# Attention over 4096 tokens: two heads' 64-row matmuls in the two halves of the array, one pair of maxima behind each block of scores, the values multiplied after every second block

## The chip, the cores and the metric

The kernel runs on one core of one Trainium2 chip. The metric is the device time of one execution, in microseconds (us). "PE" is the matmul engine, "PEld" its weight loads, DVE the vector engine, ACT the scalar engine, POOL GpSimd, SP the engine that here only issues DMAs.

## What is computed

Two layers over one activation of 512 channels and 64 x 64 positions. The first layer is group normalisation, three 1x1 projections, attention with a distance in place of the product, an output projection and a residual; the second is group normalisation, a circular convolution over the channels and a residual. The change is in the attention:

```python
AA = jnp.sum(q * q, axis=-1)
qk = jnp.einsum('bid,bjd->bij', q, k)
sim = -(AA[:, :, None] + AA[:, None, :] - 2.0 * qk) * scale
attn = jax.nn.softmax(sim, axis=-1)
out = jnp.einsum('bij,bjd->bid', attn, v)
```

There are 8 heads (b) of 64 channels (d) and 4096 tokens (i, j). `AA[:, :, None]` is the same for a whole row and drops out of the softmax, so a row needs 2 qk - AA of the key, and its own maximum.

## The kernel before

There are three stages: `projections` writes q, k, v and -AA/2 to scratch tensors in HBM, `attention` is the middle and by far the longest, `output_and_convolution` is the rest. The change touches the whole of `attention`, the scratch layout, and the stores at the end of `projections`.

**A tile** is 512 queries of two heads; there are 32 tiles (4 head pairs of 8 query chunks). The keys of a tile are taken in 32 blocks (`jt`) of 128, the blocks in 8 steps of 4. Every engine has its own hand-written program, and semaphores join them.

**Scores.** fp32 accuracy comes from a split of q and k into a high and a low part in fp32r. For one block and one head `score` (line 586) issues two matmuls of 512 columns into one PSUM bank: L590 has 128 rows (k high and k low under each other, against q high twice), L592 has 67 rows (k high against q low, the two parts of -AA/2 against ones, and a row of ones against minus the row maximum). Two heads make four matmuls in a block. `scores` has two slots of two banks, so block jt waits until ACT has read block jt-2. ACT takes the exponential of a whole block at once (L667) into `probs`, which has 8 slots.

**Values.** `times_v` (L600) multiplies the probabilities by v in plain fp32: for each head 64 output rows, head 0 into partitions 0 to 63 and head 1 into 64 to 127 of `p_out`. The trace has two records for each such matmul. PE does it for four blocks in a row, one step behind the scores.

**Maxima.** The row maxima have to be there before a tile starts, so the tile before computes them: `maximum_unit` on PE (L576) multiplies 128 queries by 512 keys with 66 rows, and `maximum_unit` on DVE (L723) reduces the bank to one number a query. There are 64 such units a tile, two banks in `max_ps`, and a unit waits until DVE has read the unit before the last. `UNITS_OF_STEPS` says how many units a step has. The first eight of a step stand one behind each head's two score matmuls; a ninth comes after the values. At the end of the tile `row_maxima` (L732) reduces over the chunks, PE turns the result with the identity (`turn_maxima`, L583), DVE copies it (L738), and ACT's queue writes it as a row into `q_two` by DMA.

**Denominators.** Of the 32 blocks POOL adds up 24 (L830, 23 additions a tile) and DVE 8 (L749, 7 additions); DVE adds the two sums (`sum_denominators`, L756, in step 0 of the next tile), PE sums over the partitions with ones (L608, after step 2), DVE takes the reciprocal in two parts (L765, steps 3 and 4) and multiplies the output (L772, step 5).

In DVE's program a step is: eight reads of maxima, then the additions and whatever else falls into this step.

## Time and profile before

| | us |
|---|---|
| median of 3 runs (3035.06 to 3041.2) | 3035.17 |
| the profiled execution | 3030.03 |
| its span | 3028.2 |

1.8 us of the profiled execution lie outside its span; it is 5.1 us shorter than the median. The span divides into the projections (to about 322 us), the maxima of tile 0 (to 374 us, nothing beside them), 32 tiles of attention (to about 2860 us) and the last stage. The section of rows below is to be read so: the page's first part gives each engine's busy time; the list of groups gives mean durations; the timelines give start and duration of single instructions, from which the distance between two starts can be read. A matmul's duration is its latency, of which much overlaps the next one; only the distance of starts is its cost.

### The profile page before, as it was taken

The page shows a single profiled execution, that of the slowest core. Times are in us where ns is not written, and L with a number is a line of the kernel's source. Part 1 is how long each engine was busy: PE and PEld are TensorE (multiplying, and loading weights), DVE is VectorE, ACT ScalarE, POOL GpSimd, SP SyncE. Part 2 cuts the span into 40 slices and gives each one's busy share as a digit, 9 for nine tenths or more (in the row PEclk, how much of TensorE's full clock was granted, in tenths as well). Part 3 has the DMA queues.
Part 4 walks back from the last instruction along what each step waited for, and adds up shares of the span by engine and source line. Part 5 has one row for each costly group of instructions (what it writes and reads, how often), then busy time and mean ns, then how long its engine had stood idle before and what let it go on. Part 6 is the DMA issues. An engine that isn't in the chain of part 4 may idle for free. (4 is left out here: it accounts for less than half of the span.)

```text
span 3028.2 us, 42885 instructions
## 1 busy us (share of the span) xinstructions
PE 2926.8 (97%) x12324; PEld 1769.6 (58%) x12324; DVE 2223.5 (73%) x2794; ACT 1224.4 (40%) x1338; POOL 2087.0 (69%) x793
## 2 busy tenths in 40 slices
PE   4999799999999999999999999999999999999797
PEld 3888455555555555555555555555555555555385
DVE  5332568887878788878788878788888888886367
ACT  2333134444444444444444444444444444444313
POOL 1111167888888888888888888888888888888603
PEclk9999689999999999999999999999999999999899
DMA  5555710000012200000123000001130000000152
GB/s 209 154 150 152 197 27 15 18 18 18 18 36 81 76 17 17 17 17 17 32 61 100 17 17 17 17 17 28 49 115 17 17 17 17 17 14 4 60 185 111
DMA packets 102616, 165.76 MB, mean 55 GB/s; under 512 B 12130, under 2 KB 29344, under 8 KB 101536
## 3 DMA queue, kind: packets, MB, share of 16 engines
q1 hardware_dynamic: 97440, 156.58, 17.6%
q10 hardware_dynamic: 5120, 8.52, 0.8%
q8 instruction: 24, 0.39, 0.1%
q14 instruction: 32, 0.26, 0.0%
HBM read 105.94 MB, written 58.98 MB: 54 GB/s over the span
## 5 line engine op out<-in xcount | busy, mean ns | idle before, releaser
L830 POOL TENSOR_TENSOR p_den_pool<-p_den_pool,p_probs 128x1024 f32<-128x1024 f32 x704 | 1924.3, 2733 | 381.8 <-ACT p_probs L667 342.5
L723 DVE TENSOR_REDUCE p_row_max<-p_max 128x1 f32<-128x512 f32 x1984 | 1368.3, 691 | 444.1 <-PE p_max L576 425.5
L667 ACT ACTIVATE p_probs<-p_scores 128x1024 f32<-128x1024 f32 x1024 | 1048.7, 1025 | 1409.5 <-PE p_scores L592 1338.8
L600 PE MATMUL p_out<-p_probs,p_v 128*64 128x512 f32 x4096 | 937.3, 600 | 0.0
L590 PE MATMUL p_scores<-p_q_one,p_k_one 128*128 128x512 f32 x2048 | 836.8, 409 | 10.4 <-issue 8.1
L592 PE MATMUL p_scores<-p_q_two,p_k_two 67*128 67x512 f32 x2048 | 815.4, 398 | 0.0
L576 PE MATMUL p_max<-p_k_max,p_q_max 66*128 66x512 f32 x1984 | 805.8, 406 | 3.9 <-DVE p_row_max L723 1.1
L600 PEld LDWEIGHTS p_out<-p_probs,p_v 128*64 128x64 f32 x4096 | 271.6, 137 | 533.6 <-issue 472.4
L590 PEld LDWEIGHTS p_scores<-p_q_one,p_k_one 128*128 128x128 f32 x2048 | 390.4, 191 | 215.3 <-issue 120.9
L576 PEld LDWEIGHTS p_max<-p_k_max,p_q_max 66*128 66x128 f32 x1984 | 375.5, 189 | 208.2 <-issue 100.6
L592 PEld LDWEIGHTS p_scores<-p_q_two,p_k_two 67*128 67x128 f32 x2048 | 391.8, 191 | 80.1
L749 DVE TENSOR_TENSOR p_den_dve<-p_den_dve,p_probs 128x1024 f32<-128x1024 f32 x192 | 278.5, 1451 | 33.7 <-ACT p_probs L667 33.7
L347 POOL TENSOR_TENSOR p_sq_lo<-p_v_and_sq,p_sq_hi 128x512 fp32r<-128x512 f32 x32 | 41.3, 1292 | 232.8 <-ACT p_sq_hi L261 232.8
L830 POOL TENSOR_TENSOR p_den_pool<-p_probs 128x1024 f32<-128x1024 f32 x32 | 75.6, 2362 | 138.4 <-ACT p_probs L667 138.4
L318 DVE SCALAR_TENSOR_TENSOR p_qk_st<-p_acc,p_qk_st 128x512 fp32r<-128x512 f32 x64 | 44.2, 691 | 161.2 <-ACT p_sq_hi L261 130.4
L765 DVE RECIPROCAL p_den_inv<-p_misc 128x256 f32<-128x256 f32 x64 | 111.9, 1749 | 1.2 <-PE p_misc L608 1.2
L380 PE MATMUL p_acc<-p_xn_hi,p_w_hi 128*128 128x512 f32 x256 | 101.5, 397 | 10.2 <-DVE p_xn_lo L306 8.9
L380 PE MATMUL p_acc<-p_xn_hi,p_w_lo 128*128 128x512 f32 x256 | 101.2, 395 | 0.0
L380 PE MATMUL p_acc<-p_xn_lo,p_w_hi 128*128 128x512 f32 x256 | 101.1, 395 | 0.0
L772 DVE TENSOR_TENSOR p_out_norm<-p_out_raw,p_den_inv 128x512 f32<-128x512 f32 x32 | 89.1, 2784 | 0.0
L756 DVE TENSOR_TENSOR p_den_sum<-p_den_dve,p_den_pool 128x1024 f32<-128x1024 f32 x32 | 80.0, 2501 | 12.3 <-POOL p_den_pool L830 12.3
L1085 POOL TENSOR_SCALAR p_o_raw<-p_y,p_mean 128x512 f32<-128x512 f32 x8 | 15.1, 1890 | 103.6 <-DVE p_minus_mean L1040 103.6
(109 smaller groups left out, 1409.4 us busy)
## 6 DMA issues: line engine op xcount, KB each, us to landing
q_scratch<-p_qk_st SPq DMA_DIRECT2D x64, 256.0 KB, 3.3
k_scratch<-p_qk_st SPq DMA_DIRECT2D x64, 256.0 KB, 3.8
p_q_one<-q_scratch SPq DMA_DIRECT2D x128, 128.0 KB, 2.9
p_k_one<-k_scratch SPq DMA_DIRECT2D x64, 256.0 KB
p_x<-x_in SPq DMA_DIRECT2D x8, 1024.0 KB, 12.3
v_scratch<-p_v_and_sq SPq DMA_DIRECT2D x32, 256.0 KB, 3.4
p_q_max<-q_scratch SPq DMA_DIRECT2D x64, 128.0 KB, 2.9
p_k_max<-k_scratch SPq DMA_DIRECT2D x64, 128.0 KB
```

The costliest lines, as they stand in the source:

```text
L380: last = nc.tensor.matmul(acc[:, p % 4, :], stationary, moving, start=(i == 0), stop=(i == 3 * CT - 1))
L576: nc.tensor.matmul(out, q_max[:, slot, h, s * P:(s + 1) * P], k_max[:, h, c * CH:(c + 1) * CH], start=True, stop=True).then_inc(max_ready, 1)
L590: nc.tensor.matmul(scores[:, jt % 2, h, :], k_one[:, h, keys], q_one[:, slot, h, :], start=True, stop=False)
L592: last = nc.tensor.matmul(scores[:, jt % 2, h, :], k_two[:, h, keys], q_two[:, slot, h, :], start=False, stop=True)
L600: last = nc.tensor.matmul(out_ps[h * D:(h + 1) * D, :], v_sb[:, jt, h * D:(h + 1) * D], probs[:, jt % PSLOTS, h, :], start=(jt == 0), stop ...
L667: nc.scalar.activation(probs[:, jt % PSLOTS, :, :], scores[:, jt % 2, :, :], ACT.Exp, scale=0.25).then_inc(probs_ready, 1)
L723: nc.vector.tensor_reduce(row_max[:, 4 * h + s, c:c + 1], max_ps[:, u % 2, :], AX.X, ALU.max).then_inc(max_read, 1)
L749: nc.vector.tensor_tensor(den_dve[:, :, :], before, probs[:, jt % PSLOTS, :, :], ALU.add).then_inc(dve_added, 1)
L756: nc.vector.tensor_tensor(den_sum[:, :, :], den_dve[:, :, :], den_pool[:, slot, :, :], ALU.add).then_inc(den_summed, 1)
L765: nc.vector.reciprocal(den_inv[:, cols], misc_ps[:, cols]).then_inc(den_inverted, 1)
L772: nc.vector.tensor_tensor(out_norm[:, slot, :], out_raw[:, :], den_inv[:, :], ALU.mult).then_inc(normalised, 1)
L830: nc.gpsimd.tensor_tensor(den_pool[:, slot, :, :], before, probs[:, jt % PSLOTS, :, :], ALU.add).then_inc(pool_added, 1)
```

## The change

**Layout.** q, k are stored by head pair, 128 rows high and 128 rows low. Head 0 lies in rows 0 to 63, head 1 in rows 64 to 127, and each matmul of scores or maxima now uses 64 rows, so that those of the two heads stand in the two halves of the array's rows.

**Scores** of a block are four terms (k high and low against q high and low; the fourth is `k_ext` against `q_ext`: the parts of -AA/2 and the row maximum), each for two heads: eight matmuls where there were four.

**Maxima.** `maximum` multiplies 128 keys by 512 queries, 64 rows, for two heads: a pair of matmuls behind the scores of each block, one pair a block, 32 pairs a tile. DVE no longer reduces along the row; it adds the key's own -AA/2 (`aa_col`, one number a partition) and takes the maximum with a running `run_max`, in one SCALAR_TENSOR_TENSOR of 128x512 for each matmul, 64 a tile. At the end of a tile `row_maxima` transposes `run_max` in 32x32 blocks and reduces it; PE turns it, and DVE's `copy_maxima` takes the last reduction out of PSUM. The banks form a ring of three (`RING`), which the denominators and the turned maxima also pass through.

```diff
+        def use_of(c, s, h):
+            u = 8 * ((c - 1) % NCH) + 2 * s + h
+            return u + (u >= DEN_USE) + (u + 1 >= TURN_USE)
...
+            def bank_free(tile, use, start):
+
+                before = use - RING
...
+                    wait(pe, max_read, UNITS * tile + 9 + before - (before > DEN_USE) - (before > TURN_USE))
...
+                for h in range(2):
+                    bank_free(tile, use_of(c, s, h), start)
+                for h in range(2):
+                    maximum(slot, c, s, h, ring[:, use_of(c, s, h) % RING, :]).then_inc(max_ready, 1)
...
+                    for jt in range(STEP):
+                        for term in range(4):
+                            if step == STEPS - 1 and 4 * jt + term == TURN_BEFORE and ahead:
+                                turn_maxima(tile + 1, chunk_ahead=(ahead == 2))
+                            score(tile, slot, STEP * step + jt, term, start)
+                        if maxima:
+                            maximum_pair(tile, 1 - slot if chunk else slot, chunk, jt, start)
+                        if jt % 2 == 0:
+                            continue
...
+                        if step >= 1:
+                            for back in (jt - 1, jt):
+                                times_v(tile, STEP * (step - 1) + back)
...
+                return nc.vector.scalar_tensor_tensor(out=run_max[:, h, :], in0=scored, scalar=own,
+                                                      in1=run_max[:, h, :], op0=ALU.add, op1=ALU.max)
...
+                nc.vector.transpose(run_turned[:, :, :].rearrange("p h n -> p (h n)"),
+                                    run_max[:, :, :].rearrange("p h n -> p (h n)")).then_inc(max_turned, 1)
...
+                nc.vector.tensor_reduce(part_max[:, :],
+                                        run_turned[:, :, :].rearrange("p h (b n) -> p (h b) n", n=32),
+                                        AX.X, ALU.max).then_inc(r_ready, 1)
```

**Values** are multiplied after every second block, two blocks at a time, still four blocks behind.

**DVE and POOL.** DVE's sum of the denominators moves from step 0 to step 1; the reciprocals read an SBUF copy that ACT now makes of the denominators; the multiplication of the output moves from DVE to POOL (`normalise`, after block 26); `probs` has 16 slots, and the blocks are divided between DVE and POOL as before.

```diff
                 for step in range(STEPS):
...
+                    chunk = (step + 1) % NCH
+                    if chunk and ahead:
+                        maxima(tile + 1, chunk)
+                    if step == STEPS - 2 and ahead:
                         row_maxima(tile + 1)
+                    if step == STEPS - 1 and ahead:
+                        if ahead == 2:
+                            maxima(tile + 2, 0, range(0, 2))
                         copy_maxima(tile + 1, after)
+                        if ahead == 2:
+                            maxima(tile + 2, 0, range(2, 4))
...
+                    if step == 1 and not start:
                         sum_denominators(tile - 1, 1 - slot)
                     for jt in range(STEP * step, STEP * (step + 1)):
                         add(tile, jt)
                     if step in (3, 4) and not start:
                         invert(tile - 1, step - 3)
```

**Transfers.** The DMAs for keys and queries are fewer and wider; `aa_col` is loaded by two DMAs a chunk whose elements are single numbers; the projections store one more small tensor (`aa_full`) a chunk, after one more ACT copy of 8x512; the DMA of the maxima's row and the output's store move from ACT's queue to SP's.

On PE, at the end of a step in the middle of a tile (L590 and L592 are scores, L576 maxima, L600 values), before:

```order
L590 MATMUL p_scores<-p_q_one,p_k_one 128x512
L592 MATMUL p_scores<-p_q_two,p_k_two 128x512
L576 MATMUL p_max<-p_k_max,p_q_max 128x512 [waits p2_max_read]
L600 MATMUL p_out<-p_probs,p_v 64x512 [waits p2_probs_ready]
L600 MATMUL p_out<-p_probs,p_v 64x512
L600 MATMUL p_out<-p_probs,p_v 64x512 [waits p2_probs_ready]
L600 MATMUL p_out<-p_probs,p_v 64x512
L600 MATMUL p_out<-p_probs,p_v 64x512 [waits p2_probs_ready]
L600 MATMUL p_out<-p_probs,p_v 64x512
L600 MATMUL p_out<-p_probs,p_v 64x512 [waits p2_probs_ready]
L600 MATMUL p_out<-p_probs,p_v 64x512
L576 MATMUL p_max<-p_k_max,p_q_max 128x512 [waits p2_max_read]
```

and now, one half of a step (L637 scores, L594 maxima, L645 values):

```order
L637 MATMUL p_scores<-p_q_hl,p_k_hl 128x512 x5
L637 MATMUL p_scores<-p_q_ext,p_k_ext 128x512 x2
L594 MATMUL p_ring<-p_q_max,p_k_max 128x512 [waits p2_max_read,p2_km_loaded7]
L594 MATMUL p_ring<-p_q_max,p_k_max 128x512
L637 MATMUL p_scores<-p_q_hl,p_k_hl 128x512 [waits p2_probs_ready]
L637 MATMUL p_scores<-p_q_hl,p_k_hl 128x512 x5
L637 MATMUL p_scores<-p_q_ext,p_k_ext 128x512 x2
L594 MATMUL p_ring<-p_q_max,p_k_max 128x512 [waits p2_max_read]
L594 MATMUL p_ring<-p_q_max,p_k_max 128x512
L645 MATMUL p_out<-p_probs,p_v 64x512 [waits p2_probs_ready]
L645 MATMUL p_out<-p_probs,p_v 64x512
L645 MATMUL p_out<-p_probs,p_v 64x512 [waits p2_probs_ready]
```

A maximum now comes once behind each block, as a pair behind one wait, and four value matmuls stand together instead of eight.

On DVE, from the last reads of maxima of step 1 to the first of step 2, and what stands there at step 6, now (L772 reads a maximum, L827 sums the denominators, L820 adds a block of probabilities):

```order
L827 TENSOR_TENSOR p_den_sum<-p_den_dve,p_den_pool 128x1024 [waits p2_den_ready]
L817 ISA [waits p2_den_summed]
L820 TENSOR_TENSOR p_den_dve<-p_probs 128x1024 [waits p2_dve_added,p2_probs_ready]
...
L794 STREAM_TRANSPOSE p_run_turned<-p_run_max 128x1024 [waits p2_r_ready,p2_max_read]
L796 REGISTER_ALU
L799 TENSOR_REDUCE p_part_max<-p_run_turned 128x32 [waits p2_r_turned,p2_max_turned]
L817 REGISTER_ALU
L818 REGISTER_ALU [waits p2_probs_ready]
L820 TENSOR_TENSOR p_den_dve<-p_den_dve,p_probs 128x1024 [waits p2_dve_added]
```

Before, the sum (L756) stood alone in step 0, where no addition is, and the last reduction of the maxima was L732:

```order
L732 TENSOR_REDUCE p_r_col<-p_row_max 128x8 [waits p2_r_turned,p2_max_read]
L736 REGISTER_ALU
L738 TENSOR_SCALAR p_r_row<-p_misc 8x128 [waits p2_r_loaded1,p2_r_turned]
L746 REGISTER_ALU
L747 REGISTER_ALU [waits p2_probs_ready]
L749 TENSOR_TENSOR p_den_dve<-p_den_dve,p_probs 128x1024 [waits p2_dve_added]
```

The sum has moved in front of an addition, and a transpose and a longer reduction stand in front of another.

## Rows read from the trace of the kernel before

**Rows 1.** The page: busy time, its share of the span, instructions; below, PE's clock by slices.

```profile
PE 2926.8 (97%) x12324; PEld 1769.6 (58%) x12324; DVE 2223.5 (73%) x2794; ACT 1224.4 (40%) x1338; POOL 2087.0 (69%) x793
...
PEclk9999689999999999999999999999999999999899
```

**Rows 2.** Windows: start:end length, busy PE, PEld, DVE, ACT, POOL, clock, DMA, GB/s.

```profile
1410.90:1488.20 77.30, 77.17 (x328) 44.33 (x326) 62.09 (x79) 33.22 (x34) 62.74 (x24) 1.00 0.08 21
```

**Rows 3.** One line's instructions: duration ns min/median/max, start us of the first and last.

```profile
L756 DVE TENSOR_TENSOR p_den_sum<-p_den_dve,p_den_pool x32: 1225/2598/2632, 473.2 to 2855.1; 128x1024 f32<-128x1024 f32 x32
```

**Rows 4.** Groups: line, engine, operation, shapes, count | busy us, mean ns | idle before, releasers.

```profile
L749 DVE TENSOR_TENSOR p_den_dve<-p_den_dve,p_probs 128x1024 f32<-128x1024 f32 x192 | 278.5, 1451 | 33.7 <-ACT p_probs L667 33.7
```

**Rows 5.** Timeline of PE: start us, duration us, instruction; across one step's values.

```profile
1506.59 0.40 PE L592 MATMUL p_scores<-p_q_two,p_k_two 67*128 67x512 f32 x1
1506.83 0.39 PE L576 MATMUL p_max<-p_k_max,p_q_max 66*128 66x512 f32 x1
1507.15 3.65 PE L600 MATMUL p_out<-p_probs,p_v 128*64 128x512 f32 x16
1510.73 0.50 PE L576 MATMUL p_max<-p_k_max,p_q_max 66*128 66x512 f32 x1
1511.08 0.40 PE L590 MATMUL p_scores<-p_q_one,p_k_one 128*128 128x512 f32 x1
```

**Rows 6.** Timeline of PEld within those values: two loads start together each time.

```profile
1508.06 0.14 PEld L600 LDWEIGHTS p_out<-p_probs,p_v 128*64 128x64 f32 x2 [0.29 <-issue]
1508.49 0.14 PEld L600 LDWEIGHTS p_out<-p_probs,p_v 128*64 128x64 f32 x2 [0.29 <-issue]
```

**Rows 7.** Timeline of PE in the channel convolution: 32-row matmuls at rows 0 and 96.

```profile
2988.45 0.39 PE L1144 MATMUL p_acc<-p_o_hi,p_taps_hi 32*128 32x512 f32 x1
2988.45 0.39 PE L1146 MATMUL p_acc<-p_o_hi,p_taps_hi 32*128 32x512 f32 x1
2988.68 0.39 PE L1144 MATMUL p_acc<-p_o_lo,p_taps_hi 32*128 32x512 f32 x1
```

**Rows 8.** Timeline: a maximum on PE and the start of its read on DVE.

```profile
1501.91 0.39 PE L576 MATMUL p_max<-p_k_max,p_q_max 66*128 66x512 f32 x1
...
1502.34 0.69 DVE L723 TENSOR_REDUCE p_row_max<-p_max 128x1 f32<-128x512 f32 x1 [3.52 <-PE p_max L576]
```

**Rows 9.** Timeline of DVE after the maxima of step 5, then PEld's wait for its read.

```profile
1527.15 1.22 DVE L749 TENSOR_TENSOR p_den_dve<-p_den_dve,p_probs 128x1024 f32<-128x1024 f32 x1
1528.28 2.85 DVE L772 TENSOR_TENSOR p_out_norm<-p_out_raw,p_den_inv 128x512 f32<-128x512 f32 x1
1531.06 0.68 DVE L723 TENSOR_REDUCE p_row_max<-p_max 128x1 f32<-128x512 f32 x1
...
1531.79 0.19 PEld L576 LDWEIGHTS p_max<-p_k_max,p_q_max 66*128 66x128 f32 x1 [0.53 <-DVE p_row_max L723]
```

**Rows 10.** POOL's additions and the reciprocals: duration ns min/median/max, first and last start.

```profile
L830 POOL TENSOR_TENSOR p_den_pool<-p_den_pool,p_probs x704: 2355/2398/3450, 394.3 to 2852.3; 128x1024 f32<-128x1024 f32 x176
...
L765 DVE RECIPROCAL p_den_inv<-p_misc x64: 1694/1750/1758, 503.3 to 2859.3; 128x256 f32<-128x256 f32 x64
```

**Rows 11.** Timelines of POOL and ACT in the middle of a tile.

```profile
1485.83 8.25 POOL L830 TENSOR_TENSOR p_den_pool<-p_den_pool,p_probs 128x1024 f32<-128x1024 f32 x3 [2.23 <-ACT p_probs L667]
...
1505.69 1.03 ACT L667 ACTIVATE p_probs<-p_scores 128x1024 f32<-128x1024 f32 x1 [0.37 <-PE p_scores L592]
```

**Rows 12.** Projections: DVE reads PSUM and SBUF while POOL works on two SBUF tensors.

```profile
84.73 0.69 DVE L318 SCALAR_TENSOR_TENSOR p_qk_st<-p_acc,p_qk_st 128x512 fp32r<-128x512 f32 x1 [1.19 <-ACT p_sq_hi L261]
84.88 1.30 POOL L347 TENSOR_TENSOR p_sq_lo<-p_v_and_sq,p_sq_hi 128x512 fp32r<-128x512 f32 x1 [7.42 <-ACT p_sq_hi L261]
```

**Rows 13.** Last stage, DVE: the same operation with a number a partition, two in succession.

```profile
2981.40 0.74 DVE L1046 SCALAR_TENSOR_TENSOR p_o_lo<-p_y,p_mean,p_o_hi 128x512 fp32r<-128x512 f32 x1
...
2982.06 1.78 DVE L1046 SCALAR_TENSOR_TENSOR p_o_lo<-p_y,p_mean,p_o_hi 128x512 fp32r<-128x512 f32 x1
```

**Rows 14.** Maxima of tile 0: a reduction of 128x1024, min/median/max ns.

```profile
L802 DVE TENSOR_REDUCE p_row_max<-p_scores x32: 1214/1222/1227, 333.0 to 372.7; 128x2 f32<-128x1024 f32 x32
```

More of the change, by code:

```diff
@@ L559, in _ @@
+            for s in range(2):
+                sp.wait_ge(out_stored[s], 16 * TILES // 2)
         @block.tensor
@@ L594, in score @@
-                if h == 1:
+                for h in range(2):
+                    rows = slice(h * D, (h + 1) * D)
+                    weight = k_ext[rows, keys] if term == 3 else k_hl[rows, term % 2, keys]
+                    moving = q_ext[rows, slot, :] if term == 3 else q_hl[rows, slot, term // 2, :]
+                    last = nc.tensor.matmul(scores[:, jt % 2, h, :], weight, moving,
+                                            start=(term == 0), stop=(term == 3))
+                if term == 3:
@@ L640, in _ @@
-            for u in range(UNITS):
-                maximum_unit(0, 0, u, scores[:, u // 2 % 2, u % 2, :], start=True)
-            turn_maxima(0, first=True)
+                    chunk = (step + 1) % NCH
+                    maxima = ahead >= (1 if chunk else 2)
+                    for jt in range(STEP):
[7 more added lines that the diff above has]
+                            continue
+                        if step == 0 and not start:
+                            for back in (jt - 1, jt):
+                                times_v(tile - 1, JT - STEP + back)
+                        if step == 1 and jt == 1 and not start:
+                            pe.wait_ge(out_copied, tile)
+                        if step >= 1:
+                            for back in (jt - 1, jt):
+                                times_v(tile, STEP * (step - 1) + back)
@@ new lines, in attend @@
+                    if step == 2 and not start:
+                        denominators(tile - 1, last_tile=(ahead == 0))
+            pe.wait_ge(qm_loaded[0], 16 * QM_DMAS)
+            for c in range(NCH):
+                pe.wait_ge(km_loaded[c], 16 * KM_DMAS)
+                for s in range(4):
+                    i = 4 * c + s
+                    if i >= 2:
+                        pe.wait_ge(first_read, 2 * (i - 1))
+                    for h in range(2):
+                        maximum(0, c, s, h, scores[:, i % 2, h, :]).then_inc(first_ready, 1)
@@ new lines, in maxima @@
+            def maxima(ahead, c, blocks=range(4)):
+                for s in blocks:
+                    for h in range(2):
+                        taken = taken_through(ahead, c, s, h)
+                        dve.wait_ge(max_ready, taken)
+                        if c == 0 and s == 0:
+                            dve.wait_ge(max_turned, ahead)
+                        else:
+                            dve.wait_ge(max_read, taken - 2)
+                        maximum(c, s, h, ring[:, use_of(c, s, h) % RING, :]).then_inc(max_read, 1)
```

431 lines of the change are left out of this document (218 added, 213 removed).

## The prediction

> **What bounds the kernel now.** I read the page's busy times first, then a window of one tile, then single instructions. The page shows PE busy for 97% of the span at the full clock nearly everywhere, DVE for 73% and POOL for 69% [rows 1]. The window of one tile shows the same without the ends: of 77.30 us PE is busy 77.17, DVE 62.09, POOL 62.74, ACT 33.22 [rows 2]. Tiles follow each other every (2855.1 - 473.2)/31 = 76.8 us, by the once-a-tile sum of the denominators [rows 3]. So PE sets the pace, and I check that its instructions add up. Outside the values a matmul costs the distance of starts, 0.23 to 0.24 us [rows 5, 7]; I take 0.235. Values cost 0.43 for each start of two (one a head, 64 columns each) [rows 6], and a tile has 64 such starts. From the maximum ahead of a block of values to the second matmul behind it are 1511.08 - 1506.83 = 4.25 us [rows 5]; two ordinary distances (0.47) and eight starts (3.44) leave 0.34 us, the price of switching to the 64-column form and back. A tile is then 192 x 0.235 = 45.1 (128 scores, 64 maxima), 64 x 0.43 = 27.5, eight switches 2.7, the denominators 2 x 0.43 = 0.9 and about 0.5 for turning the maxima: 76.7 against 76.8. PE waits for almost nothing, and there is a reason: DVE's other work (additions, reciprocals, sum) stands where PE multiplies values for about 3.8 us and asks DVE for nothing.
>
> **The change on PE.** The scores of a block become four pairs where four single matmuls were, its maxima one pair where two singles were. The convolution shows what such a pair costs: the 32-row matmuls L1144 and L1146, at rows 0 and 96 with 128 columns each, start together at 2988.45, and the next pair 0.23 later [rows 7]. For 64 rows at 0 and 64 no row exists; the bounds are 0.235 a pair (side by side) and 0.47 (one after the other), and I take 0.235, the nearest row. A tile then has 160 pairs: 37.6. Values stay 27.5, denominators 0.9, turning takes 0.6 with its own change of form. The switches double, 16 x 0.34 = 5.4. Sum 72.0, so PE alone would give back 4.8 us a tile.
> The Trainium skill, TensorEngine Tiling (Array Packing), Key Properties, says that a change of tiling mode drains TensorE; the 0.34 us of the rows is what that drain costs here, and it is already paid 16 times above.
>
> **The change on DVE: the read of a maximum.** It was a reduction of PSUM, 0.69 us [rows 8]. It becomes an operation on PSUM and one SBUF tensor with one number a partition. Without that number the operation takes 0.69 [rows 12]; with it, on SBUF, 0.74 with the next one starting 0.66 after it [rows 13]. I take 0.74 and 0.66; the other bound is 0.69 and 0.61. While POOL was at work on two SBUF tensors the operation on PSUM and SBUF kept its 0.69 [rows 12], so I let it run free of POOL. The Trainium skill, SBUF — State Buffer, Who interferes with whom, has the rule: one SBUF input does not contend with GpSimd, two do; the trace agrees on both (L318 above, L772 below).
>
> **The change in the order: where DVE's other work fits.** Time counts from the first score of a step. A half of a step is 10 pairs, four starts of values and a switch: 2.35 + 1.72 + 0.34 = 4.41. The first pair of maxima, m0, starts at about 1.04, m1 at 2.21. A read starts 0.43 after its matmul [rows 8], so m0's first bank is read from 1.47 to 2.21. The ring has three banks and a pair needs two free ones, so m1 waits for that read. Before, after such a wait, the weight load came 0.05 after the read's end (1531.06 + 0.68 to 1531.79) and the first matmul then took 0.1 longer [rows 9]. So m1 starts at 2.36 and not 2.21: 0.15 lost, 16 times a tile, 2.4. PE's tile: 74.4, a half step 4.56.
> DVE has read m1 by 1.47 + 4 x 0.66 = 4.11. m2 is readable at 4.56 + 1.47 = 6.03, and nothing stands between them in DVE's program (in step 7 one small copy): 1.92 us of idling. m2 and m3 are read by 8.67; the next step's m0 is readable at 9.12 + 1.47 = 10.59. Everything else of the step stands here, in 1.92 us. What is longer delays the read of the next m0, hence the next m1, which heads PE's queue: behind it stand the values, and behind these the scores. PE stops.
>
> **What stands in that gap.** An addition of two SBUF tensors starts the next operation after 1.13 (1527.15 to 1528.28) [rows 9]; unblocked it lasts 1.22 us, its mean over the kernel is 1.451 [rows 4]. A reciprocal takes 1.75, less 0.08 of overlap [rows 10]. POOL blocks two-SBUF work of DVE: L772, 128x512, took 2.85 instead of 0.69 behind L749, since POOL's next addition had come first [rows 9], and POOL's durations spread from 2.36 to 3.45 [rows 10]. POOL does three additions one after the other a step [rows 11]. The one for the step's third block starts when its exponential (1.03 us [rows 11]) is done: last score 5.4, readable 5.8, POOL from 6.9 to 9.3; the fourth block's follows at once. DVE comes at 8.67 and waits 0.6.
> - Steps 2, 5, 7: 0.6 + 1.13 = 1.7. Fits.
> - Steps 3, 4: with the reciprocal 3.4, over by 1.5 each: 3.0.
> - Step 1: the sum 0.6 + 1.13, then the addition behind POOL's waiting one, 2.2 + 1.13: 5.1, over by 3.2.
> - Step 6: the transpose, the reduction, the addition. The reduction of 128x1024 has a row, 1.22 [rows 14]; the transpose of 128x1024 has none. Bounds are 0.6 (half of it) and 2.4 (twice), I take 1.2. 2.4 + 1.13 = 3.5, over by 1.6. If POOL has it blocked too, 3.8; I keep 1.6 and leave the rest to the range.
> - Step 0: nothing.
>
> Sum 7.8. A tile becomes 74.4 + 7.8 = 82.2, 5.4 more than 76.8; 31 tiles 167.
> The same page on tiling, PSUM Bottleneck, warns that tiling speeds up TensorE but not the reading of PSUM; by the rows too the 64 reads stay and get no shorter.
>
> **What costs nothing or little.** POOL takes over the output's product (0.7 to 1.4 us by size against its 2.4 for 128x1024 [rows 10]): 23 x 2.48 + 1.4 + eight blocked spells of 0.9 = 66 of 82, hidden behind PE. If POOL fell behind, the sum in step 1 would wait; it has a whole step of room. ACT's copy of the denominators (as large as half an exponential) falls into its idle time. The row of maxima now goes through SP's queue behind loads that are long issued; it is copied in the middle of step 7, some 4 us before the fourth term of block 0 wants it. Maxima of tile 0: 2 x 0.66 a pair against (372.7 - 333.0)/31 = 1.28 [rows 14], 1 us; `aa_col`'s loads of single numbers, without a row, 0 to 10 us, taken as 0. The projections' extra copy lies beside PE.
> 3030.03 + 167 + 1 = 3198 for the profiled execution; the median stood 5 us above it: **3203 us**.
>
> **Rivals.**
> A. *Slower by less: POOL is not in the way.* If the additions fall on POOL's gaps as most did before (mean 1.451 against 1.22), the overruns are 0.3, 2 x 0.9 and 1.6, together 3.7: 78.1 a tile, 3030 + 40 + 1 + 5 = 3076.
> B. *Faster: PE's saving arrives.* DVE is needed for 64 x 0.66 + 15 = 57 of the tile's us, so on average there is room. If its rest fits the gaps (the point of decision is 1.92 us a step), the tile is 74.4 and the time 3030 - 74 + 5 = 2961, at best 72.0 and 2886. Against it: DVE's order is fixed, and by the rows 2.8 us stand in steps 3 and 4 even with POOL away. For it: with reads at the lower bound (0.69, 0.61) the loss per pair and the overruns shrink by 1.7 us a tile, which takes A down to 76.4 and to no change, 3025.
> C. *The pairs do not run side by side.* 160 x 0.235 = 37.6 more a tile: above 4200.
> D. *The reads contend with POOL after all,* because of the number a partition. Then DVE's 42 us of reads and POOL's 57 exclude each other: over 100 us a tile, about 3900.
>
> **How the numbers follow.** The forecast (3110 to 3270) gets 0.48; its top is a blocked step 6 and some of the other additions. A (3040 to 3110) gets 0.18, no change 0.04, B 0.24 (a bit over half of it below 2960), C and D 0.03 each. Range 2955 to 3270. A measurement of this kernel can tell 0.2% from no change; slower by more: 0.48 + 0.18 + 0.06 = 0.72, within 0.04, faster 0.24.
>
> **What would show it.** Scores of two heads starting within 0.01 us and 0.235 apart: the PE term. Idle time of PE before the second maximum of steps 2, 4, 5 and 7, ended by DVE's reads, of about 3.2, 1.5, 1.5 and 1.6: the gap. Additions of 1.8 us, and one of 3.4 behind the sum: POOL. DVE idle 1.9 us in the middle of each step. If PE never waits for DVE's reads, B is true; if PE waits 1 us or less, A. The forecast is wrong if the transpose takes far from 1.2 us or if the ring releases m1 earlier than I read it.

## The result, and the profile after it

| | before | after |
|---|---|---|
| median | 3035.9 us (4 runs, 3035.06 to 3041.2) | 3315.06 us (4 runs, 3308.85 to 3317.49) |
| profiled execution, span | 3030.03, 3028.2 us | 3317.11, 3315.3 us |

The ratio is 1.0912, with a 95% interval of 1.0892 to 1.0933. The kernel became 9% slower. The forecast was 3203, with a range that ended at 3270: the direction was right, the size (+168) was too small by 111 us, and the time lies outside the range.

The page of the changed kernel, to be read against [rows 1]:

```profile
PE 2915.4 (88%) x16420; PEld 1560.0 (47%) x16420; DVE 2327.8 (70%) x2825; ACT 1254.2 (38%) x1378; POOL 2084.6 (63%) x829
...
L820 DVE TENSOR_TENSOR p_den_dve<-p_den_dve,p_probs 128x1024 f32<-128x1024 f32 x192 | 370.6, 1930 | 31.3 <-ACT p_probs L732 31.3
...
L820 DVE TENSOR_TENSOR p_den_dve<-p_probs 128x1024 f32<-128x1024 f32 x32 | 97.8, 3056 | 9.8 <-DVE p_den_sum L827 5.2
```

PE's share fell from 97% to 88%, and no engine took its place: the shares of DVE (73% to 70%) and POOL (69% to 63%) fell too. Something makes PE wait that is itself not busy all the time. The additions' mean rose from the 1451 ns of [rows 4] to 1930, and the one behind the sum lasts 3056. The list of all waits names who makes whom wait (engine, line, releaser: us in total, times, longest):

```profile
DVE p_run_max L772 <- PE p_ring L594: 590.1, 386, 4.5
...
PEld p_ring L594 <- DVE p_run_max L772: 341.0, 457, 3.5
...
PE p_ring L594 <- DVE p_run_max L772: 172.7, 102, 3.1
...
PEld p_ring L594 <- DVE p_run_max L771: 114.9, 31, 5.3
```

PE and DVE wait for each other over the ring of maxima: DVE 590 us for PE, PE's weight loads 456 us for DVE. That is the picture of two engines that take turns. Now DVE's timeline over steps 0, 1 and 2 of one tile (start, duration of the group, engine, operation, count, idle time before it):

```profile
1426.01 2.75 DVE L772 SCALAR_TENSOR_TENSOR p_run_max<-p_ring,p_aa_col,p_run_max 128x512 f32<-128x512 f32 x4 [1.81 <-PE p_ring L594]
1430.58 2.75 DVE L772 SCALAR_TENSOR_TENSOR p_run_max<-p_ring,p_aa_col,p_run_max 128x512 f32<-128x512 f32 x4 [1.81 <-PE p_ring L594]
1435.14 2.75 DVE L772 SCALAR_TENSOR_TENSOR p_run_max<-p_ring,p_aa_col,p_run_max 128x512 f32<-128x512 f32 x4 [1.82 <-PE p_ring L594]
1437.81 1.81 DVE L827 TENSOR_TENSOR p_den_sum<-p_den_dve,p_den_pool 128x1024 f32<-128x1024 f32 x1
1439.83 3.12 DVE L820 TENSOR_TENSOR p_den_dve<-p_probs 128x1024 f32<-128x1024 f32 x1 [0.20 <-DVE p_den_sum L827]
1442.87 2.73 DVE L772 SCALAR_TENSOR_TENSOR p_run_max<-p_ring,p_aa_col,p_run_max 128x512 f32<-128x512 f32 x4
```

In the middle of step 1 DVE idles 1.82 us; behind its last read stand the sum and an addition, 5.1 us. The next read starts at 1442.87 and not a step (9.12) behind 1430.58, at 1439.70, and PE's timeline shows what that does:

```profile
1440.20 0.41 PE L637 MATMUL p_scores<-p_q_ext,p_k_ext 64*128 64x512 f32 x2
1443.66 0.50 PE L594 MATMUL p_ring<-p_q_max,p_k_max 64*128 64x512 f32 x2 [3.05 <-DVE p_run_max L772]
```

PE stands still for 3.05 us ahead of the second pair of maxima of step 2. All this was forecast. What was not forecast stands at the end of step 6. First DVE, then POOL, then PE:

```profile
1404.89 1.25 DVE L794 STREAM_TRANSPOSE p_run_turned<-p_run_max 128x1024 f32<-128x1024 f32 x1
1406.17 1.22 DVE L799 TENSOR_REDUCE p_part_max<-p_run_turned 128x32 f32<-128x1024 f32 x1
1407.31 2.81 DVE L820 TENSOR_TENSOR p_den_dve<-p_den_dve,p_probs 128x1024 f32<-128x1024 f32 x1
1410.04 1.40 DVE L771 TENSOR_SCALAR p_run_max<-p_ring,p_aa_col 128x512 f32<-128x512 f32 x2
```

```profile
1406.65 5.68 POOL L904 TENSOR_TENSOR p_den_pool<-p_den_pool,p_probs 128x1024 f32<-128x1024 f32 x2
```

```profile
1407.16 0.41 PE L637 MATMUL p_scores<-p_q_ext,p_k_ext 64*128 64x512 f32 x2
1410.83 0.50 PE L594 MATMUL p_ring<-p_q_max,p_k_max 64*128 64x512 f32 x2 [3.27 <-DVE p_run_max L771]
1411.26 3.60 PE L645 MATMUL p_out<-p_probs,p_v 128*64 128x512 f32 x8
```

DVE's addition comes at 1407.31 while POOL has two additions from 1406.65 on, and lasts 2.81 us instead of 1.22. PE waits 3.27 us. And then the eight value matmuls last 3.60 us, where four starts of 0.43 were 1.72. The windows of these stretches say why (us, busy time and count of each engine, then the granted clock):

```profile
1404.00:1407.57 3.57, 3.56 (x24) 1.76 (x20) 3.50 (x5) 1.17 (x2) 3.57 (x3) 1.00 0.00 0
1407.57:1410.83 3.26, 0.00 (x0) 0.00 (x1) 3.26 (x3) 1.02 (x1) 3.12 (x2) 1.00 0.00 0
1410.83:1414.80 3.97, 3.97 (x12) 0.96 (x12) 1.95 (x3) 0.00 (x0) 1.50 (x1) 0.57 0.00 0
```

PE is full, then stands still for 3.26 us, and behind that the granted clock is 0.57, most of the stretch at the lower of its two levels, 1.2 GHz. Added up from the clock records of the trace, 271 us of the span lie at that level, against 117 before; of those 117 none lies in the tiles, where the kernel before kept the full clock from 408 to 2858 us.

The next tile, step by step, each from its first read of a maximum to the next step's; the rows are steps 7, 0, 1, 2 and, behind the dots, 6 (the clock of steps 3 to 5 is 1.00):

```profile
1495.36:1508.65 13.29, 10.67 (x54) 4.68 (x56) 7.44 (x11) 2.19 (x3) 7.73 (x3) 0.87 0.02 5
1508.65:1518.12 9.47, 9.14 (x58) 4.71 (x56) 5.57 (x8) 4.63 (x6) 3.52 (x3) 1.00 0.39 112
1518.12:1530.41 12.29, 10.01 (x64) 4.94 (x60) 10.27 (x10) 6.08 (x6) 10.17 (x5) 1.00 0.01 2
1530.41:1543.33 12.92, 12.12 (x54) 5.57 (x56) 7.29 (x10) 2.72 (x4) 6.57 (x3) 0.74 0.00 0
...
1573.42:1585.91 12.49, 10.01 (x64) 4.95 (x60) 10.60 (x11) 6.01 (x6) 11.29 (x6) 1.00 0.00 1
```

The half clock comes right behind the two long steps, 1 and 6. Taken in this way over 27 tiles, from the starts of the reads, the means of the kernels are (us; steps 0 to 7, and the whole tile; the forecast's steps hold no stretch at the lower clock):

| | 0 | 1 | 2 | 3 | 4 | 5 | 6 | 7 | tile |
|---|---|---|---|---|---|---|---|---|---|
| forecast | 9.1 | 12.3 | 10.0 | 10.6 | 10.6 | 9.1 | 10.7 | 9.7 | 82.2 |
| after | 9.32 | 12.29 | 11.68 | 10.65 | 10.40 | 9.05 | 12.50 | 11.45 | 87.3 |
| e1, values every fourth | 9.10 | 11.51 | 11.07 | 9.75 | 8.93 | 8.93 | 9.27 | 9.94 | 78.5 |
| e2, sum in step 0 | 9.41 | 9.15 | 10.01 | 10.65 | 10.40 | 9.05 | 12.49 | 12.44 | 83.6 |
| e3, reciprocals mid-step | 9.36 | 12.30 | 11.92 | 9.15 | 9.15 | 9.15 | 12.49 | 12.33 | 85.9 |
| e4, addition of step 6 mid-step | 9.37 | 12.30 | 11.71 | 10.65 | 10.40 | 9.05 | 10.82 | 10.60 | 84.9 |
| e5, e2 to e4 together | 9.51 | 9.16 | 10.00 | 9.15 | 9.15 | 9.15 | 10.82 | 10.63 | 77.6 |
| e6, POOL nearly idle | 9.32 | 9.80 | 10.00 | 10.04 | 9.94 | 9.06 | 10.92 | 10.98 | 80.1 |
| e10, POOL's product after block 22 | 9.32 | 12.30 | 11.55 | 10.65 | 10.40 | 9.05 | 11.94 | 11.52 | 86.7 |
| e7, e1 with the sum in step 0 | 9.15 | 8.98 | 9.84 | 9.75 | 8.93 | 8.93 | 9.27 | 9.96 | 74.8 |

### The profile page after: what moved, and what is told of

Same layout as the page of the kernel before. It is cut to its first block and busy times, and to the rows that moved or that the text cites. A ratio compares the mean times of both kernels' runs of the same rounds, so it can differ in the third digit from the quotient of the medians.

```text
span 3315.3 us, 50911 instructions
## 1 busy us (share of the span) xinstructions
PE 2915.4 (88%) x16420; PEld 1560.0 (47%) x16420; DVE 2327.8 (70%) x2825; ACT 1254.2 (38%) x1378; POOL 2084.6 (63%) x829
## 5 line engine op out<-in xcount | busy, mean ns | idle before, releaser
L772 DVE SCALAR_TENSOR_TENSOR p_run_max<-p_ring,p_aa_col,p_run_max 128x512 f32<-128x512 f32 x1922 | 1322.6, 742 | 591.9 <-PE p_ring L594 590.1
L732 ACT ACTIVATE p_probs<-p_scores 128x1024 f32<-128x1024 f32 x1024 | 1049.2, 1026 | 1620.0 <-PE p_scores L637 1399.5
L645 PE MATMUL p_out<-p_probs,p_v 128*64 128x512 f32 x4096 | 1042.1, 631 | 0.0
L637 PE MATMUL p_scores<-p_q_hl,p_k_hl 64*128 64x512 f32 x6144 | 956.6, 414 | 21.3 <-issue 21.3
L637 PEld LDWEIGHTS p_scores<-p_q_hl,p_k_hl 64*128 64x128 f32 x6144 | 549.7, 188 | 555.6 <-issue 462.0
L594 PE MATMUL p_ring<-p_q_max,p_k_max 64*128 64x512 f32 x1984 | 450.8, 448 | 275.8 <-DVE p_run_max L772 172.7
L645 PEld LDWEIGHTS p_out<-p_probs,p_v 128*64 128x64 f32 x4096 | 255.5, 140 | 439.3 <-issue 400.7
L594 PEld LDWEIGHTS p_ring<-p_q_max,p_k_max 64*128 64x128 f32 x1984 | 194.6, 188 | 486.1 <-DVE p_run_max L772 341.0
L637 PE MATMUL p_scores<-p_q_ext,p_k_ext 64*128 64x512 f32 x2048 | 408.2, 391 | 0.0
L820 DVE TENSOR_TENSOR p_den_dve<-p_den_dve,p_probs 128x1024 f32<-128x1024 f32 x192 | 370.6, 1930 | 31.3 <-ACT p_probs L732 31.3
L637 PEld LDWEIGHTS p_scores<-p_q_ext,p_k_ext 64*128 64x128 f32 x2048 | 197.6, 187 | 43.5
L836 DVE RECIPROCAL p_den_inv<-p_den_raw 128x256 f32<-128x256 f32 x64 | 111.2, 1739 | 2.8 <-ACT p_den_raw L744 2.8
L820 DVE TENSOR_TENSOR p_den_dve<-p_probs 128x1024 f32<-128x1024 f32 x32 | 97.8, 3056 | 9.8 <-DVE p_den_sum L827 5.2
## 6 DMA issues: line engine op xcount, KB each, us to landing
p_x<-x_in SPq DMA_DIRECT2D x8, 1024.0 KB, 12.3
```

The source lines that it names most:

```text
L594: return nc.tensor.matmul(out, k_max[rows, jt * P:(jt + 1) * P], q_max[rows, slot, :], start=True, stop=True)
L637: last = nc.tensor.matmul(scores[:, jt % 2, h, :], weight, moving, start=(term == 0), stop=(term == 3))
L645: last = nc.tensor.matmul(out_ps[h * D:(h + 1) * D, :], v_sb[:, jt, h * D:(h + 1) * D], probs[:, jt % PSLOTS, h, :], start=(jt == 0), stop ...
L732: nc.scalar.activation(probs[:, jt % PSLOTS, :, :], scores[:, jt % 2, :, :], ACT.Exp, scale=0.25).then_inc(probs_ready, 1)
L772: return nc.vector.scalar_tensor_tensor(out=run_max[:, h, :], in0=scored, scalar=own, in1=run_max[:, h, :], op0=ALU.add, op1=ALU.max)
L820: nc.vector.tensor_tensor(den_dve[:, :, :], before, probs[:, jt % PSLOTS, :, :], ALU.add).then_inc(dve_added, 1)
```

## The experiments

The theory to be tested, T, is the forecast's mechanism with what the trace added: DVE's fixed order has to fit its other work behind the last read of a step; what does not fit stops PE, and the longest stops also cost clock. Its rivals: S, the cadence costs by itself, through its changes of form on PE; P, POOL's blocking is the whole cost. The lines are those of the changed kernel. Runs e2, e3 and e6 have one timed execution each.

**e1: the values at every fourth block again.** All else as changed.

```diff
-                        if jt % 2 == 0:
-                            continue
...
-                        if step >= 1:
-                            for back in (jt - 1, jt):
-                                times_v(tile, STEP * (step - 1) + back)
+                    if step >= 1:
+                        for back in range(STEP):
+                            times_v(tile, STEP * (step - 1) + back)
```

> The changed kernel with one thing undone: the values are again multiplied after every fourth block, four blocks at a time; layout, pairs, ring, DVE's order and POOL stay. Theory T (DVE's fixed order: it idles 1.82 us in the middle of each step, and what stands behind its last read has only 1.9 us before PE stops): a step of PE becomes 20 x 0.235 + 8 x 0.43 + 0.34 = 8.5, with 0.46 lost to the ring 8.9; DVE's eight reads then end at 1.5 + 8 x 0.67 = 6.9, the idling in the middle is gone and 3.6 us are free behind them. Overruns remain in step 1 (1.4 to 2.7) and step 6 (1.8): a tile of 76 to 80 instead of 87, time 2985 to 3085. Rival S (the form switches that the cadence doubles are the cost): eight switches fewer, 8 x 0.34 = 2.7 a tile, time about 3230. Rival P (POOL blocking DVE is the cost): little change, since POOL does the same work, about 3250 to 3315.

Measured: 3057.14 us, 1.0054 times the kernel before, interval 1.0032 to 1.0075. So 258 of the 279 us come with the cadence, far more than S gives it, and P had left 3250 or more. DVE is why: its eight reads of a step now follow each other, and what it idled in the middle of a step stands behind them. The additions are even longer than after (a mean of 2322 ns against 1930) and mostly harmless. T also expected 1.8 us too much in step 6; that step is 9.27 against 8.93 of a free one, 0.3 too much. One place is left over, step 1:

```profile
1492.36 2.91 DVE L824 TENSOR_TENSOR p_den_sum<-p_den_dve,p_den_pool 128x1024 f32<-128x1024 f32 x1
1495.47 3.13 DVE L817 TENSOR_TENSOR p_den_dve<-p_probs 128x1024 f32<-128x1024 f32 x1 [0.20 <-DVE p_den_sum L824]
1498.52 2.74 DVE L769 SCALAR_TENSOR_TENSOR p_run_max<-p_ring,p_aa_col,p_run_max 128x512 f32<-128x512 f32 x4
```

Sum and addition take 6.2 us together, step 1 is 11.5 us long, PE stops for 2.3 to 2.5 us, and the clock is halved for 3.4 us behind it in each of the 27 tiles.

**e2: the sum at the end of step 0.** The values stay at every second block.

```diff
-                    if step == 1 and not start:
+                    if step == 0 and not start:
                         sum_denominators(tile - 1, 1 - slot)
```

Here and in e3, e4, e5 and e7 the edit also writes DVE's reads of a step as two halves of four; their order stays.

> The changed kernel with DVE's sum of the denominators moved from the end of step 1 to the end of step 0, where nothing stands. Theory T: step 1 falls from 12.29 us to that of an undisturbed one, 9.13, step 0 stays at 9.13 since the sum takes 1.8; 3.2 us a tile, about 30 tiles, time about 3220. Rival P: the sum and the addition still meet POOL, each waiting for it once: half of that or less, 3270 or more. Rival S: 3315.

Measured: 3209.28 us. T's place for the cost holds, P and S fall. Step 1 gives 3.14 us, as T gave, and step 2, behind it, 1.67 more since its clock now stays up. But step 7 lost 0.99: behind step 6 the clock fell in 25 of 27 tiles where it had fallen in 14. Together 3.7 us a tile. T had neither of these two, and its 3220 came close because they partly cancel.

**e3: the reciprocals between the two halves of the reads of steps 3 and 4.**

```diff
...
+                    if step in (3, 4) and not start:
+                        invert(tile - 1, step - 3)
...
-                    if step in (3, 4) and not start:
-                        invert(tile - 1, step - 3)
```

> The changed kernel with the two reciprocals moved from the end of steps 3 and 4 to the middle of these steps, between the reads of the second and the third pair of maxima. A reciprocal reads one SBUF tensor and is not blocked by POOL. Theory T: it fills the 1.82 us of idling (1.74 us long) and frees 1.66 at the end, so steps 3 and 4 fall from 10.64 and 10.39 to about 9.2: 2.7 us a tile, time about 3235. Rivals P and S: nothing that costs is touched, 3315.

Measured: 3275.72 us, half of what T gave. In the steps themselves T is right: 10.65 and 10.40 become 9.15 and 9.15, which is 2.75 us a tile or 80 us. Step 7 gave 0.88 back and step 2 0.24. The half clock fills 363 us of the span instead of 271, and step 7 has it in every tile. A gain far from the long stops went together with a clock that fell more often behind them; what decides it is not settled here.

**e4: the addition of step 6 between the halves of its reads.**

```diff
...
+                    if step == STEPS - 2:
+                        add(tile, STEP * step)
...
+                    if step != STEPS - 2:
+                        add(tile, STEP * step)
```

> DVE's addition of step 6 moves from behind the transpose and the reduction to between the two halves of the reads of step 6; nothing else changes. Theory T (what DVE has to do behind the last read of a step must fit until PE's next pair; the rest stops PE, and the longest stop also halves PE's clock in the step behind it): step 6 falls from 12.5 us to about 10.2, step 7 from 11.45 to about 9.9, 3.8 us a tile times 31, about 3195 us, and PE's clock is at the half level in about 50 us less of the span. Theory P (the addition is blocked by POOL wherever it stands, and costs the same): 3300 to 3315. Theory S (the cadence costs by its changes of form on PE, whatever DVE does): 3315.

Measured: 3247.49 us. T's direction and its clock (222.6 us at the lower level, 48 less), but 68 us instead of 120. In the middle of the step POOL blocks the addition too:

```profile
1541.60 3.04 DVE L820 TENSOR_TENSOR p_den_dve<-p_den_dve,p_probs 128x1024 f32<-128x1024 f32 x1
1544.56 2.74 DVE L772 SCALAR_TENSOR_TENSOR p_run_max<-p_ring,p_aa_col,p_run_max 128x512 f32<-128x512 f32 x4
```

The next read starts 2.96 us behind the addition's start, 1.1 more than the 1.82 that DVE idles there, and step 6 becomes 10.82 and not 10.2. This much of P is true. Step 7 is 10.60 where T had 9.9; the clock falls in only 2 of the 27 tiles there, and the rest of it is PE's loop (e9 below).

**e6: POOL out of the way.** POOL's additions for the denominators are cut from 512 columns a head to 8, so most of POOL's share of the denominators is left out of the output.

```diff
+            nc.gpsimd.memset(den_pool[:, :, :, :], 0.0)
...
-                nc.gpsimd.tensor_tensor(den_pool[:, slot, :, :], before, probs[:, jt % PSLOTS, :, :],
+                nc.gpsimd.tensor_tensor(den_pool[:, slot, :, 0:8], before, probs[:, jt % PSLOTS, :, 0:8],
```

> The changed kernel with POOL's additions cut to 8 of 512 columns of each head, so that most of POOL's share of the denominators is left out; number and order of the instructions stay. DVE's additions are then hardly ever blocked. Theory T: overruns remain by DVE's own work: step 1 2.3 against 1.9, steps 3 and 4 2.8, step 6 2.5 + 1.1 = 3.6; that is 0.4 + 2 x 0.9 + 1.7 = 3.9 instead of 3.2 + 1.5 + 1.3 + 3.4 = 9.4, and PE's clock no longer drops after step 6 (1.7): about 7.2 us a tile, time about 3100. Rival P: all overruns go, a tile of 74.5, time about 2960. Rival S: 3315.

Measured: 3096.38 us, the time that T gave. The additions, in both their forms (shortest, median and longest in ns):

```profile
L820 DVE TENSOR_TENSOR p_den_dve<-p_den_dve,p_probs x192: 1201/1216/1226, 406.7 to 2913.0; 128x1024 f32<-128x1024 f32 x192
L820 DVE TENSOR_TENSOR p_den_dve<-p_probs x32: 1215/1225/1227, 397.4 to 2865.3; 128x1024 f32<-128x1024 f32 x32
```

Every addition is 1.2 us, so the longer ones were POOL's doing. Blocking, with the clock that its stops cost, is worth 219 us of the kernel; yet without it the tile is still 80.1 us, and the kernel slower than before. Step 6 is 10.92, beside the 10.7 that the forecast gave for an unblocked addition. One step of T failed here: the clock was to stay up behind step 6, and it still fell in step 7 of 9 of the 27 tiles, 5 times behind a stop of PE of 1.7 us in step 6 and 4 times behind the way back of PE's loop (1.9 to 2.0 us, see e9).

**e10: POOL's product out of step 6.** The trace of the changed kernel has POOL's multiplication of the output between its additions of blocks 26 and 27:

```profile
1405.40 1.30 POOL L912 TENSOR_TENSOR p_out_norm<-p_out_raw,p_den_inv 128x512 f32<-128x512 f32 x1
```

```diff
-NORMALISE_AFTER = 26
+NORMALISE_AFTER = 22
```

> The changed kernel with one number changed: POOL multiplies the output behind its addition of block 22, in step 5, and no longer behind that of block 26, in step 6. In the trace of the changed kernel that product (1.30 us) stands between POOL's additions of blocks 26 and 27 and moves the latter from 1405.4 to 1406.65, so that it lies over DVE's addition of step 6, which comes at 1407.31 and lasts 2.81. Theory N (the forecast missed the blocking there because it left the product out of POOL's order): the addition meets only the end of block 27's, lasts about 1.7, step 6 falls from 12.5 to about 11.4 and the clock falls less often in step 7: 1.1 to 1.9 us a tile, 3255 to 3280. Rival P (POOL has always one of its additions in the way, with or without the product): 3315, step 6 at 12.5.

Measured: 3300.07 us, 15 less than the changed kernel: a third of N's gain. DVE's addition of step 6 falls from 2.75 us to 2.20 in the mean of 31 tiles, and step 6 from 12.50 to 11.94; N had 1.7 and 11.4. The clock still falls in step 7 of 15 of the 27 tiles. So the product explains about a third of the blocked 1.5 us (2.75 less the 1.22 of a free addition), and the rest is POOL's own addition of block 27, which lies over the start of DVE's with the product gone too. POOL's two additions of blocks 26 and 27, and DVE's:

```profile
1479.81 4.93 POOL L904 TENSOR_TENSOR p_den_pool<-p_den_pool,p_probs 128x1024 f32<-128x1024 f32 x2
```

```profile
1483.55 2.27 DVE L820 TENSOR_TENSOR p_den_dve<-p_den_dve,p_probs 128x1024 f32<-128x1024 f32 x1
```

The two of POOL end at 1484.74, 1.19 us behind the start of DVE's addition.

**e5: all three moves together.** Sum in step 0, reciprocals and step 6's addition in the middle of their steps; the edit is those of e2, e3 and e4.

> The values stay at every second block; on DVE the sum goes to the end of step 0, the reciprocals into the middle of steps 3 and 4, the addition of step 6 into the middle of step 6. T: steps 9.3, 9.15, 10.0, 9.15, 9.15, 9.05, 10.2, 9.9, a tile of about 76 against 87.3, which is 3315 - 31 x 11.4 = 2960 us (2940 to 3020), faster than the kernel before. S: 3315. P: not under 3230, since the additions are still blocked by POOL.

Measured: 3028.21 us, ratio 0.9962, interval 0.9942 to 0.9982: 0.4% faster than the kernel before, with the values still at every second block. The order of DVE alone is worth 287 us, so S and P fall. T's range of 2940 to 3020 was too low too, by step 6 (above), and by step 7, which is 9.8 us in one tile and 11.4 or more in the next. PE's timeline at the end of such a step 7:

```profile
1540.72 1.94 PE L645 MATMUL p_out<-p_probs,p_v 128*64 128x512 f32 x8
1544.85 0.96 PE L637 MATMUL p_scores<-p_q_hl,p_k_hl 64*128 64x512 f32 x6 [2.20 <-issue]
```

PE stands 2.20 us with nothing that the profile shows waited for. That is the longest of 12 such places, the others have 1.6 us and more, and PE's loop over tiles takes two tiles a turn: 13 turns, 12 ways back.

**e9: four tiles in a turn of PE's loop,** otherwise e5.

```diff
-            with pe.Fori(0, (TILES - 6) // 2, 1) as k:
-                attend(2 * k + 3, 1)
-                attend(2 * k + 4, 0)
+            with pe.Fori(0, (TILES - 8) // 4, 1) as k:
+                for i in range(4):
+                    attend(4 * k + 3 + i, (1, 0)[i % 2])
+            attend(TILES - 5, 1)
+            attend(TILES - 4, 0)
```

> The kernel with DVE's work spread (values at every second block), and on PE four tiles in each turn of the loop instead of two: 5 turns back instead of 12. In the spread kernel PE stood still for 2.2 to 2.8 us from the last values of step 7 to the first scores of the next tile at 12 places, every second tile, with nothing that the profile shows waited for. Theory L (the turn of PE's loop costs that, where only four values are queued ahead of it): 5 such gaps instead of 12 and 7 x 1.7 = 12 us less, about 3016. Theory M (it belongs to every second tile, by its slot or its loads): still 12 gaps and 3028.

Measured: 3016.07 us, ratio 0.9923, interval 0.9907 to 0.994. From the last of the values to the first scores over 1.5 us pass at 5 places instead of 12, 308 us apart. Theory L holds: the way back of PE's loop costs it about 1.7 us where two blocks of values stand ahead of it. With four blocks ahead of it (e7) the step 7 of such tiles is 10.0 to 10.7 against 9.7, so most of it was hidden before; that the longer row of matmuls hides it is my reading, and was not tried by itself. The Trainium skill, Runtime: NRT & Kernel Launch, Instruction fetch mechanics, says that a taken branch to a far target stops the engine for a fetch of instructions; the 12 and 5 gaps agree with that, and no run here parts the fetch from the branch itself.

**e7: the values at every fourth block, and the sum in step 0.** The edits of e1 and e2.

> The values at every fourth block again, as in the run of that name, and DVE's sum at the end of step 0, where DVE idled 3.2 us in that run. T: step 1 falls from 11.5 to about 9.0 and step 2 loses the half clock (11.05 to 9.95): 78.4 - 3.6 = 74.8 us a tile, about 2945 us (2910 to 2965). P (the sum is stretched by POOL wherever it stands, and stops PE there): 3020 to 3057. S (only the cadence matters): 3057.

Measured: 2945.36 us, ratio 0.969, interval 0.9675 to 0.9705: 3.1% faster than the kernel before, and where T put it. Steps 0 and 1 of a tile on DVE:

```profile
1429.95 5.44 DVE L769 SCALAR_TENSOR_TENSOR p_run_max<-p_ring,p_aa_col,p_run_max 128x512 f32<-128x512 f32 x8 [0.95 <-PE p_ring L594]
1435.31 1.62 DVE L824 TENSOR_TENSOR p_den_sum<-p_den_dve,p_den_pool 128x1024 f32<-128x1024 f32 x1
1438.92 5.43 DVE L769 SCALAR_TENSOR_TENSOR p_run_max<-p_ring,p_aa_col,p_run_max 128x512 f32<-128x512 f32 x8 [2.00 <-PE p_ring L594]
1444.27 2.91 DVE L817 TENSOR_TENSOR p_den_dve<-p_probs 128x1024 f32<-128x1024 f32 x1
1447.88 1.41 DVE L769 SCALAR_TENSOR_TENSOR p_run_max<-p_ring,p_aa_col,p_run_max 128x512 f32<-128x512 f32 x2 [0.71 <-PE p_ring L594]
```

The sum fills idle time in step 0; in step 1 the addition alone, blocked as it is, leaves 0.71 us. PE's windows of this tile are full again (its steps 0, 1 and 2):

```profile
1429.95:1438.92 8.97, 8.95 (x58) 4.54 (x56) 6.98 (x9) 4.62 (x6) 6.61 (x3) 1.00 0.74 178
1438.92:1447.88 8.96, 8.96 (x58) 4.61 (x56) 8.25 (x9) 4.11 (x5) 6.68 (x4) 1.00 0.17 31
1447.88:1457.71 9.83, 9.83 (x62) 4.88 (x60) 8.18 (x9) 4.70 (x6) 8.91 (x4) 1.00 0.16 30
```

One move of one operation is worth 112 us here. The tile is 74.8 us against 77.30 before [rows 2]. The forecast's saving of 4.8 us for PE had sixteen changes of form in it; with the eight that stand here its terms give 4.8 + 2.7 = 7.5, of which 2.5, a third, arrive. Most of the rest is PE's wait for the ring: a step without an overrun takes 8.93, and by the same terms its matmuls take 20 x 0.235 + 8 x 0.43 + 0.34 = 8.5. On PE the four pairs of maxima of step 1 above start 1.24, 1.34 and 1.34 us apart, where five ordinary distances are 1.18.

e5 and e7 lie 83 us apart, and S gives 84 for the eight changes of form between them. That agreement is chance. Step 5, which has no overrun in either, differs by 0.22 us, not by 0.34; the bulk of the 2.8 us between the tiles is step 6 (10.82 against 9.27) and step 7 (10.63 against 9.96), while step 3 is shorter in e5 (9.15 against 9.75).

**e8: the kernel before with the cadence alone.** Its values are multiplied at every second block, and nothing else is changed.

```diff
+                        if i % 4 != 3:
+                            continue
...
-                        for jt in range(STEP * (step - 1), STEP * step):
-                            times_v(tile, jt)
+                        if step >= 1:
+                            for back in (i // 2 - 1, i // 2):
+                                times_v(tile, STEP * (step - 1) + back)
```

> The kernel before with one edit: its values are multiplied at every second block, two blocks at a time, still four behind. S: eight more changes of form a tile, 8 x 0.34 x 31 = 84 us more, about 3120. T: besides these, DVE idles 2 us in the middle of each step and has 2 us behind its last read, so that an addition and a reciprocal (1.2 to 2.9 and 2.85 us) no longer fit: 2 us more in each of steps 3 and 4, 0 to 0.6 in the others, together 3.0 to 7 us a tile more, 3210 to 3330.

Measured: 3552.99 us, ratio 1.1689, interval 1.1661 to 1.1717, beyond both. DVE shows T's pattern, and worse (step 3):

```profile
1542.90 2.80 DVE L724 TENSOR_REDUCE p_row_max<-p_max 128x1 f32<-128x512 f32 x4 [2.07 <-PE p_max L576]
1545.62 2.46 DVE L750 TENSOR_TENSOR p_den_dve<-p_den_dve,p_probs 128x1024 f32<-128x1024 f32 x1
1548.00 1.74 DVE L766 RECIPROCAL p_den_inv<-p_misc 128x256 f32<-128x256 f32 x1
1549.67 3.31 DVE L724 TENSOR_REDUCE p_row_max<-p_max 128x1 f32<-128x512 f32 x5
1556.73 1.40 DVE L724 TENSOR_REDUCE p_row_max<-p_max 128x1 f32<-128x512 f32 x2 [3.76 <-PE p_max L576]
```

PE stops behind this for 1.91 us, and the eight value matmuls that follow take 3.51 us, where the eight ahead of them took 1.94:

```profile
1550.35 0.50 PE L576 MATMUL p_max<-p_k_max,p_q_max 66*128 66x512 f32 x1 [1.91 <-DVE p_row_max L724]
...
1552.18 3.51 PE L600 MATMUL p_out<-p_probs,p_v 128*64 128x512 f32 x8
```

The idle 2.07 us are the 2 that T named, but the additions last 2237 ns in the mean instead of 1451, and the clock is at its lower level for 492 us of the span instead of 117, which can be up to half of those 375 us, 188. How the rest of the 512 us divides was not taken apart. The cadence is dear in both kernels, so its price is no matter of the 64-row tiles alone.

## Why the prediction was right in direction and wrong in size

- **Pairs side by side at 0.235: right.** The pairs at 1406.24 and 1406.47 are 0.23 apart. Rival C is out.
- **The read: right.** A read takes 742 ns and the next starts 0.67 behind it, beside POOL or not. Rival D is out.
- **DVE's idling of 1.92 us in mid-step: 1.82.** Rival B needed that room to be filled, and it is not.
- **Overruns of steps 1, 3 and 4: right,** and with them the direction. 12.29, 10.65 and 10.40 against 12.3, 10.6 and 10.6. Rival A, in which POOL is not in the way, is out: e6 shows that the blocking is there. The new transpose took 1.246 us, against the 1.2 that I took between 0.6 and 2.4.
- **Step 6, "If POOL has it blocked too, 3.8; I keep 1.6 and leave the rest to the range": wrong.** It is blocked in each of the 27 tiles; the addition takes 2.81, and the step 12.50 instead of 10.7. 1.8 us a tile. The addition comes some 11 us into the step, and by the forecast's own times POOL's addition of the fourth block ends at 11.7: 0.6 us of blocking was in the numbers, and I charged none. POOL's product, which stands in this step, was counted in POOL's total and not in its order; by e10 it is 0.56 of the 1.8. I took the transpose's time as the open question, and it was the blocking.
- **The clock: missing.** The prediction lets PE stop for 3 us and more and charges the stop alone. Behind steps 1 and 6 the clock halves; step 2 is 11.68 instead of 9.98 (it falls in 21 of 27 tiles; where it stays up the step is 9.98), step 7 is 12.24 instead of 10.59 in the 14 tiles where it falls. In the mean that is 1.70 and 0.86 us a tile.
- **The way back of PE's loop: missing.** In step 7, where no clock falls, one tile has 9.7 us as forecast, the next 11.4. 0.89 us a tile.
- **The sum.** 1.80 + 1.70 + 0.86 + 0.89 = 5.2 for the 5.1 us by which a tile is longer than 82.2 (step 0 has 0.2 more, steps 4 and 5 together 0.2 less). Times 29 tiles that is 148 us. The last two, counted at 82.2 each, were 66.4 and 66.7, 31 us less together. That leaves 117; the forecast for the profiled execution was 3198, it took 3317.11, 119 more. The 76.8 of the kernel before is a mean with its two short last tiles in it (73.8 and 66.4); a full tile took 77.30 [rows 2], so PE's terms, which add up to 76.7, lack 0.6 us of a full tile.
- **What the steps themselves miss.** The forecast's 3203 was likeliest at 0.48 for 3110 to 3270; a quarter of the chance lay on faster, by filling DVE's idle time, which DVE's fixed order does not do.
- **Range.** The top of 3270 was "a blocked step 6 and some of the other additions", 3.8 - 1.6 = 2.2 us a tile. It had no place for a cost that a stop brings beyond itself.

Of the rules from the Trainium skill in the prediction: TensorEngine Tiling (Array Packing), Key Properties, says that a change of tiling mode drains TensorE; the changes of form were charged 0.34 us each and a step without an overrun came out right (9.05 against 9.1). The trace agrees with that price; no run here shows that it is a drain. SBUF — State Buffer, Who interferes with whom: two SBUF inputs contend with GpSimd and one does not; e6 agrees on the first (1.93 to 1.22 us in the mean), the reads' unchanged 742 and 744 ns with POOL busy and nearly idle on the second.

## What to carry to other kernels

When two engines hand each other work in a fixed order, a busy share of 70% says nothing about room: write down what stands behind the last hand-over of each step, add it up with the blocked durations, and compare it with the time until the next one. A finer interleaving on the one engine needs the other's side work cut just as fine; e5 and e7 gained 287 and 370 us over the changed kernel by moving one to four DVE operations each and, in e7, by restoring the coarser cadence. Price a stop of TensorE of two or three microseconds at more than its length, since the clock behind it can be part of the bill.

## What the runs showed of the hardware that was not expected

- The clock fell to 1.2 GHz for 3.4 or 6.8 us at a time behind stops of PE of about 3 us, and the eight value matmuls behind such a stop took 3.60 us instead of 1.94 (those of e5 above). It fell behind shorter stops too: in e1 behind one of 2.3 to 2.5 us in each of the 27 tiles, in e8 behind the one of 1.91 us at 1550.35, in e6 behind 1.7 to 2.0 us, in e5 three times behind the way back of PE's loop (1.8 to 2.2 us). Behind the same step 6 of 12.49 us it fell in 14 of 27 tiles in the changed kernel, in 25 in e2 and in all 27 in e3, so the length of the stop alone does not decide.
- An addition of 128x1024 on DVE lasted up to 3.3 us beside POOL (3.06 in the mean of those behind the sum) and 1.2 without it, and it was blocked in mid-step (3.04) as well as at the end. Moving one product of POOL by four blocks (e10) changed the blocking of one addition by 0.55 us.
- The way back of PE's loop left PE idle for 1.6 to 2.2 us behind eight value matmuls, and the idle time moved with the loop's turns (12 places, then 5).
